# Gated cross-attention with a routed FFN: the last group in halves, the FFN's rstd applied late, a new interleaving

**Trace summary.** The page is one execution under the profiler, slowest core; times in us unless marked ns, Lnnn a source line. Parts: engine busy times, 40 slices in busy tenths (PEclk is TensorE's granted clock), DMA queues, the critical chain, the costliest instruction groups (busy, mean ns, idle before and its releaser), DMA issues.

```text
span 398.7 us, 7149 instructions; the slowest of 8 cores (396.8 to 398.7 us)
## 1 busy us (share of the span) xinstructions
PE 368.1 (92%) x2011; PEld 318.0 (80%) x2011; DVE 287.4 (72%) x427; ACT 227.6 (57%) x384; POOL 269.3 (68%) x206
## 2 busy tenths in 40 slices
PE   2499899999999999999999999999999999989746
PEld 1498789878998889878998899978998789767533
DVE  1587869974897469973897469973896589899432
ACT  3165449852786339752776349662876458958200
POOL 3405717977399948977499939976599869769610
PEclk9999999999999999999999999999999999999968
DMA  7953120013300060014200061015100020430000
GB/s 185 312 178 107 26 107 29 0 54 118 120 2 1 2 210 28 1 54 145 95 1 2 0 213 26 5 50 199 40 2 1 20 88 1 142 151 3 0 0 26
DMA packets 7718, 27.37 MB, mean 69 GB/s; under 512 B 1152, under 2 KB 3200, under 8 KB 5504
## 3 DMA queue, kind: packets, MB, share of 16 engines
q1 hardware_dynamic: 7680, 26.92, 20.3%
HBM read 26.65 MB, written 0.26 MB: 68 GB/s over the span
## 4 chain that ended last, share of the span: by engine, by line
PE 82%; DVE 6%; issue 4%; ACT 3%; DMA 2%; POOL 1%; SPq 1%; DVEq 0%; ACTq 0%; POOLq 0%
PE psum L1096 26%; PE psum L1097 25%; PE psum L1098 25%; PE psum L1140 4%; DMA x_in<-in_x 2%; DVE running_max L762 1%; PE psum L1416 1%; DVE ctx_lo L722 1%; DVE acc L821 1%; ACT scoresT L477 1%; POOL pT_lo L360 1%; DVE oT_lo L808 1%; ACT pT_hi L508 1%; PE psum L1411 1%; DVE psum L804 1%
## 5 line engine op out<-in xcount | busy, mean ns | idle before, releaser
L360 POOL TENSOR_TENSOR pT_lo<-scoresT,pT_hi 128x512 fp32r<-128x512 f32 (+1 forms) x104 | 132.3, 1299 | 60.2 <-ACT pT_hi L508 59.7
L477 ACT ACTIVATE scoresT<-psum 128x512 f32<-128x512 f32 (+1 forms) x104 | 59.2, 594 | 37.4 <-PE psum L1098 31.3
L762 DVE TENSOR_TENSOR running_max<-psum,running_max 128x512 f32<-128x512 f32 (+1 forms) x88 | 60.5, 688 | 17.6 <-ACT scoresT L477 13.4
L508 ACT ACTIVATE pT_hi<-scoresT 128x512 fp32r<-128x512 f32 (+1 forms) x104 | 62.9, 628 | 17.9 <-PE psum L1098 15.7
L774 DVE TENSOR_TENSOR scoresT<-scoresT,psum 128x1024 f32<-128x1024 f32 (+1 forms) x64 | 63.7, 1012 | 7.2 <-PE psum L1140 7.2
L492 ACT ACTIVATE scoresT<-scoresT 128x1024 f32<-128x1024 f32 (+1 forms) x64 | 57.1, 895 | 16.2 <-DVE scoresT L774 16.0
L790 DVE TENSOR_TENSOR psum<-psum,scoresT 128x512 f32<-128x512 f32 x88 | 61.0, 694 | 3.5
L1096 PE MATMUL psum<-ctx_hi,wk_lo 128*128 128x402 f32 (+1 forms) x128 | 46.6, 364 | 15.3 <-DVE ctx_lo L722 15.3
L1096 PE MATMUL psum<-wv_hi,ctx_lo 128*128 128x256 f32 (+1 forms) x208 | 58.7, 282 | 0.0
L1097 PE MATMUL psum<-wv_lo,ctx_hi 128*128 128x256 f32 (+1 forms) x208 | 58.4, 281 | 0.0
L1098 PE MATMUL psum<-wv_hi,ctx_hi 128*128 128x256 f32 (+1 forms) x208 | 58.4, 281 | 0.0
(11 more groups left out here) (131 smaller groups left out, 689.2 us busy)
## 6 DMA issues: line engine op xcount, KB each, us to landing
wq_raw<-in_Wq SPq DMA_DIRECT2D x8, 1024.0 KB, 5.9
wo_raw<-in_Wo SPq DMA_DIRECT2D x7, 1024.0 KB, 5.0
wk_raw<-in_Wk SPq DMA_DIRECT2D x8, 256.0 KB, 2.6
wv_raw<-in_Wv SPq DMA_DIRECT2D x4, 512.0 KB, 3.6
ctx_raw<-in_ctxT SPq DMA_DIRECT2D x4, 402.0 KB, 10.2
last_wo_raw<-in_Wo SPq DMA_DIRECT2D x1, 1024.0 KB, 7.8
WbT<-in_WbT SPq DMA_DIRECT2D x1, 1024.0 KB, 9.3
ctx_raw<-in_ctxT SPq DMA_DIRECT2D x4, 201.0 KB, 4.9
```

The lines of the kernel that those rows point to most:

```text
L360: pool.tensor_tensor(lo[0:n, :], sT[0:n, kt, :], f32(hi[0:n, :]), ALU.subtract)\
L477: act.activation(sT[0:n, kt, :], bank(kt % S_RING)[0:n, :], ACT.Copy).then_inc(s_ev, 1)
L508: act.activation(p_slot(g, kt)[0][0:n, :], sT[0:n, kt, :], ACT.Copy).then_inc(p_hi_s, 1)
L762: dve.tensor_tensor(rmax[0:n, :], bank(kt % S_RING)[0:n, :], so_far, ALU.max).then_inc(mx_s, 1)
```

**Old kernel.**

| what | value |
|---|---|
| time, median of 3 (lowest to highest) | 400.19 us (399.9 to 400.44) |
| the profiled execution: its own time | 400.2 us |
| its span on the slowest core (all cores 396.8 to 398.7) | 398.7 us |
| TensorE busy | 368.1 us, 92% |
| VectorE busy | 287.4 us, 72% |
| ScalarE busy | 227.6 us, 57% |
| GpSimd busy | 269.3 us, 68% |
| mean granted clock of the cores | 0.986 to 0.990 |

**Task.**

```python
x = x + tanh(g_xattn) * xattn(layernorm(x), ctx)   # 32 query heads, 8 key/value heads of 128, 1601 keys
x = x + tanh(g_ffn)   * ffn(layernorm(x))

def ffn(xf):                                        # xf: tokens x 512
    probs = softmax(xf @ W_router.T)                # 8 experts
    topk_p, topk_i = top_k(probs, 2)
    topk_p = topk_p / sum(topk_p)
    combine = sum(one_hot(topk_i, 8) * topk_p[..., None], axis=1)
    h = einsum('nd,erd->ner', xf, A_stack) * combine[..., None]     # rank 16
    return xf @ W_base.T + b_base + einsum('ner,eor->no', h, B_stack) * 2.0
```

**Patch.**

1. The last group's output is normalised, split and projected in halves. The normalisation writes to SBUF (`csum`) in two halves of 256 columns, each split by itself; the projection makes the left and right 256 columns of the output in two banks, with heads 0 and 1 for both ahead of heads 2 and 3. The accumulation and the statistics are made per half of the columns, and aggregated together. The scaled bias `tgbb` is computed before the last row inverse.
2. Ahead of the FFN's products only the mean is subtracted. rstd scales the argument of the router's exp, and the gate that multiplies the output (`tgr` = rstd * tanh gate). The order of the top two doesn't depend on a positive factor per token.
3. The lists of instructions of TensorE, VectorE, ScalarE and GpSimd of all group steps are interleaved anew; each list has the same operations for these groups as before.

```diff
+ def normalise_last(i):
+     half = slice(i * 2 * TOK, (i + 1) * 2 * TOK)
+     if i == 0:
+         dve.wait_ge(pv_mm, KT * KVH)
+         dve.wait_ge(rc_s, KVH)
+     dve.tensor_tensor(csum[:, half], pv_bank(KVH - 1)[:, half], rrow[:, half], ALU.mult)\
+        .then_inc(last_on, 1)
+ def last_o_hi_part(i):
+     half = slice(i * 2 * TOK, (i + 1) * 2 * TOK)
+     act.wait_ge(last_on, i + 1)
+     if i == 0:
+         act.wait_ge(o_mm, KVH - 1)
+     act.activation(oT[0][:, half], csum[:, half], ACT.Identity, bias=bv[:, KVH - 1:KVH])\
+        .then_inc(last_o_hi, 1)
+ def last_o_lo(i):
+     half = slice(i * 2 * TOK, (i + 1) * 2 * TOK)
+     dve.wait_ge(last_o_hi, i + 1)
+     dve.scalar_tensor_tensor(oT[1][:, half], csum[:, half], bv[:, KVH - 1:KVH], f32(oT[0][:, half]),
+                              ALU.add, ALU.subtract).then_inc(last_o_split, 1)
+ def project_last(i, h):
+     if h % 2 == 0:
+         pe.wait_ge(last_o_split, 1 + h // 2)
...
+     cols = slice(i * DM // 2, (i + 1) * DM // 2)
+     product(last_u(i), [o[:, h * TOK:(h + 1) * TOK] for o in oT], [w[:, h, cols] for w in wo7],
+             h == 0, h == GQ - 1, last_o_mm if h == GQ - 1 else None)
+ def accumulate_last(i):
+     half = slice(i * DM // 2, (i + 1) * DM // 2)
+     dve.wait_ge(last_o_mm, i + 1)
+     dve.scalar_tensor_tensor(acc[:, half], last_u(i), tg[:, 0:1], acc[:, half], ALU.mult, ALU.add)\
+        .then_inc(last_add, 1)
+     dve.wait_ge(last_add, i + 1)
+     dve.bn_stats(f_stats[:, 6 * i:6 * i + 6], acc[:, half]).then_inc(f_stat, 1)
...
+ gated_base_bias()
  row_inverse(g + 1)
- normalise(g + 1)
- o_lo(g + 1)
+ for i in range(0, 2):
+     normalise_last(i)
+ last_o_lo(0)
  accumulate(g)
- accumulate(g + 1)
- dve.wait_ge(bb_ld, 16)
- dve.tensor_scalar(tgbb[:, :], bb[:, :], tg[:, 1:2], None, ALU.mult).then_inc(f_bias, 1)
+ last_o_lo(1)
+ for i in range(0, 2):
+     accumulate_last(i)
...
- dve.wait_ge(o_add, KVH)
- step(dve.bn_stats(stats[:, :], acc[:, :]))
- step(dve.bn_aggr(mv[:, :], stats[:, :]))
+ dve.wait_ge(f_stat, 2)
+ step(dve.bn_aggr(mv[:, :], f_stats[:, :]))
+ dve.tensor_scalar(xn[:, :], acc[:, :], mv[:, 0:1], None, ALU.subtract).then_inc(f_xn_s, 1)
  dve.tensor_scalar(veps[:, :], mv[:, 1:2], EPS, None, ALU.add).then_inc(f_var, 1)
- dve.wait_ge(f_rstd, 1)
- dve.tensor_scalar(xn[:, :], acc[:, :], mv[:, 0:1], rstd[:, :], ALU.subtract, ALU.mult)\
-    .then_inc(f_xn_s, 1)
...
- act.activation(f_sm[:, 1:2], f_sm[:, 0:1], ACT.Exp).then_inc(f_ex, 1)
+ act.wait_ge(f_rstd, 1)
+ act.activation(f_sm[:, 1:2], f_sm[:, 0:1], ACT.Exp, scale=rstd[:, :]).then_inc(f_ex, 1)
...
  pool.tensor_tensor(rstd[:, :], veps[:, :], half_neg[:, :], ALU.pow).then_inc(f_rstd, 1)
+ pool.wait_ge(f_rstd, 1)
+ pool.tensor_tensor(tgr[:, :], rstd[:, :], tg[:, 1:2], ALU.mult).then_inc(f_tgr, 1)
  pool.wait_ge(f_bias, 1)
- pool.wait_ge(o_add, KVH)
+ pool.wait_ge(last_add, 2)
  pool.tensor_tensor(f_x1b[:, :], acc[:, :], tgbb[:, :], ALU.add).then_inc(f_x1b_s, 1)
...
- dve.scalar_tensor_tensor(f_o[:, :], bank(2), tg[:, 1:2], f_x1b[:, :], ALU.mult, ALU.add)\
+ dve.scalar_tensor_tensor(f_o[:, :], bank(2), tgr[:, :], f_x1b[:, :], ALU.mult, ALU.add)\
```

Of the new interleaving, the end of TensorE's list for the last two groups:

```diff
+        for kt in range(0, 2):
             values(g, kt)
         max_transposes(g + 1)
+        values(g, 2)
         max_spread(g + 1)
...
-        for h in range(0, 3):
+        project(g, 0)
+        values(g + 1, 6)
+        for h in range(1, 3):
             project(g, h)
-        for kt in range(6, 11):
+        for kt in range(7, 11):
             values(g + 1, kt)
...
         project(g, 3)
         for h in range(0, 4):
-            project(g + 1, h)
+            project_last_part(h)
```

More of the change, by code:

```diff
@@ L106, in build @@
     stats = sb("stats", [P, 6])
+    f_stats = sb("ffn_stats", [P, 12])
+    tgr = sb("tanh_gate_rstd", [P, 1])
     mv = sb("mean_var", [P, 2])
@@ L257, in u_bank, with last_u @@
     def u_bank(g):
-        return bank(7 if g < KVH - 1 else 6)
+        return bank(7)
+    def last_u(i):
+        return bank(6 + i, DM // 2)
     def p_slot(g, kt):
@@ L394, in _ @@
                 split_wo(g, 0)
-                for kt in range(0, 2):
+                for kt in range(0, 7):
                     p_lo(g, kt)
                 split_wo(g, 1)
-                for kt in range(2, 13):
+                for kt in range(7, 13):
                     p_lo(g, kt)
@@ L404, in _ @@
             else:
-                for kt in range(0, 6):
+                for kt in range(0, 7):
                     p_lo(g, kt)
                 split_wo(g, 0)
[L408 to L411, removed]
+                for kt in range(7, 10):
                     p_lo(g, kt)
                 split_wo(g, 1)
-                split_wq(g + 2, 1)
+                for kt in range(10, 13):
+                    p_lo(g, kt)
                 split_wk(g + 2)
+                for i in range(0, 2):
+                    split_wq(g + 2, i)
         g = KVH - 2
-        for i in range(0, 2):
-            split_wo(g, i)
-        for kt in range(0, 13):
+        p_lo(g, 0)
+        split_wo(g, 0)
+        for kt in range(1, 6):
+            p_lo(g, kt)
+        split_wo(g, 1)
+        for kt in range(6, 13):
             p_lo(g, kt)
@@ L559, in _ @@
                     exp(g, b)
+                k_hi(g + 1, 1)
+                exp(g, 2)
+                k_hi(g + 1, 2)
                 for kt in range(0, 2):
                     p_hi(g, kt)
[L562 to L565, removed]
+                k_hi(g + 1, 3)
+                p_hi(g, 2)
+                exp(g, 3)
+                for kt in range(3, 5):
                     p_hi(g, kt)
-                exp(g, 3)
+                exp(g, 4)
+                p_hi(g, 5)
+                v_hi((g + 1) // 2, 4)
+                p_hi(g, 6)
+                exp(g, 5)
+                p_hi(g, 7)
                 for kt in range(0, 2):
                     evict(g + 1, kt)
[L570 to L577, removed]
-                    p_hi(g, kt)
[L579 to L587, removed]
+                v_hi((g + 1) // 2, 5)
+                evict(g + 1, 2)
+                p_hi(g, 8)
+                exp(g, 6)
+                p_hi(g, 9)
+                exp(g, 7)
+                evict(g + 1, 3)
+                v_hi((g + 1) // 2, 6)
+                for kt in range(10, 13):
+                    p_hi(g, kt)
+                for kt in range(4, 6):
                     evict(g + 1, kt)
                 inverse_rows(g)
-                evict(g + 1, 7)
+                for kt in range(6, 8):
+                    evict(g + 1, kt)
                 o_hi(g)
@@ L595, in _ @@
                 q_copy(g + 1)
+                exp(g, 0)
+                p_hi(g, 0)
                 k_hi(g + 1, 0)
[L597 to L600, removed]
                 for b in range(1, 3):
                     exp(g, b)
-                k_hi(g + 1, 2)
-                for kt in range(1, 3):
+                p_hi(g, 1)
+                q_hi(g + 1)
+                k_hi(g + 1, 1)
+                for kt in range(2, 4):
                     p_hi(g, kt)
-                k_hi(g + 1, 3)
+                exp(g, 3)
                 evict(g + 1, 0)
-                p_hi(g, 3)
-                evict(g + 1, 1)
-                exp(g, 3)
                 for kt in range(4, 6):
                     p_hi(g, kt)
-                exp(g, 4)
-                p_hi(g, 6)
-                evict(g + 1, 2)
-                v_hi((g + 1) // 2, 0)
[L617 to L622, removed]
-                    evict(g + 1, kt)
[L624 to L629, removed]
+                k_hi(g + 1, 2)
+                for b in range(4, 6):
+                    exp(g, b)
+                for kt in range(1, 3):
+                    evict(g + 1, kt)
+                k_hi(g + 1, 3)
+                p_hi(g, 6)
+                evict(g + 1, 3)
+                p_hi(g, 7)
+                evict(g + 1, 4)
+                p_hi(g, 8)
+                exp(g, 6)
+                v_hi((g + 1) // 2, 0)
+                p_hi(g, 9)
+                evict(g + 1, 5)
+                exp(g, 7)
+                for kt in range(10, 13):
+                    p_hi(g, kt)
+                v_hi((g + 1) // 2, 1)
+                for kt in range(6, 8):
+                    evict(g + 1, kt)
+                v_hi((g + 1) // 2, 2)
+                for kt in range(8, 10):
                     evict(g + 1, kt)
@@ L648, in _ @@
             p_hi(g, kt)
+        q_hi(g + 1)
+        p_hi(g, 3)
         for c in range(1, 3):
@@ L658, in _ @@
         k_hi(g + 1, 3)
-        p_hi(g, 6)
+        for kt in range(6, 8):
+            p_hi(g, kt)
         v_hi((g + 1) // 2, 4)
-        for kt in range(2, 4):
-            evict(g + 1, kt)
-        for b in range(5, 7):
+        evict(g + 1, 2)
+        for b in range(5, 8):
             exp(g, b)
-        p_hi(g, 7)
-        exp(g, 7)
-        v_hi((g + 1) // 2, 5)
+        evict(g + 1, 3)
+        p_hi(g, 8)
         evict(g + 1, 4)
-        for kt in range(8, 10):
```

(193 more changed lines are left out.)

113 lines of the change are left out of this document (37 added, 76 removed).

**Effect.** New time over old: 0.9952, so close to no change.

The changed kernel takes 398.62 us (median of 12 runs, 397.89 to 399.53) against 400.22 us for the kernel before. The ratio is 0.9952 with an interval of 0.9937 to 0.9967: faster by 0.3 to 0.6%; the medians differ by 1.6 us. The profiled execution has a span of 397.0 us on its slowest core. That is core 1, where it was core 0 before.

What follows compares the result with a forecast made beforehand. The body was taken as TensorE-bound, the end as a serial chain: 1.0 + 2.8 + 0.7 - 0.3 = 4.2 us, plus 0.4 from the body's order, gave 395.6 us, range 393.0 to 398.6.

Steps and rivals of the forecast that it cites:

- its own four parts: Wait before xn's transpose: bias 0.3, half of accumulation and statistics 0.7, variance, power and handovers 1.1, subtraction 0.9; counted as 2.8 us.
- Failed step 1: Body, group steps: the new order of instructions was counted as 0.4 us gained.
- Its way to the other side: Body and FFN: interleaving starves TensorE 0.8 us per group step, clock low through FFN, ending near 402.5 us; slower 0.10.
- Failed step 2: Last group's normalisation: three passes in overlapping halves make the first half ready about 1.0 us earlier; halved matmuls the same work.
- Failed step 3: Last projection: a shorter gap may keep the clock up, 0 to 1.8 us, counted 0.7, less 0.3 in the FFN.

**Why the prediction was wrong.**

The forecast was 395.6 us, in a range of 393.0 to 398.6; 398.6 was measured. The direction and the main mechanism were right, and the sum was too large by 3 us.

**What made the kernel faster.** The main cause of the gain is that the FFN's rstd is no longer applied ahead of the products. From the end of the last projection to the first transpose of xn TensorE waited 4.8 us before and 2.2 after; on cores whose clock fell alike the stretch from the projection's start to the transpose became 2.65 us shorter (9.42 to 6.77), and 2.4 us on cores that kept the clock. The prediction had taken 2.8 us off for this wait; its own four parts (0.3, 0.7, 1.1 and 0.9) add up to 3.0. With rstd applied ahead of the products again and all else kept, the kernel took 400.55 us instead of 398.5, and that stretch was 1.88 us longer, where the prediction had 2.0 for it: the wait for GpSimd's power (0.82 us) and the meeting of VectorE's subtraction with GpSimd's addition (1.41 us instead of 0.49) came back. The halves of accumulation and statistics and the bias moved ahead, forecast at 1.0 us, are worth the other 0.5 to 0.8. From the first row maximum to the end the eight cores took 343.3 us on average before and 340.7 after: the new end gains about 3.1 us there, and the new order of the body takes 0.6 of them away. The medians of the slowest core differ by less, 1.6 us in the first set of runs and 2.3 in the second; the starts, told of below, blur them.

**Failed step 1: the order of the body, forecast as a gain of 0.4 us.** It is a loss. Between the first row maximum and the last row sum the kernel took 316.8 us before and 317.5 after, on all cores, and so did each old and each new order, whatever end it was joined to. With the new end and the old order the kernel took 396.64 us, 1.9 to 2.0 us under the changed kernel, inside the range. With the new order in the first six steps and the old one in the last, the stretch was 318.0 us: the six steps lose 1.2 us and the last gives 0.45 back. The prediction had read from TensorE's 49.64 of 50 us busy that a new order can return little and may lose as much, and then counted a gain nevertheless, with no row for it. Its way to the other side, 0.8 us lost in each of seven group steps, had the sign right; it was about 0.1 us a step. In the traces the loss is not in the waits. Between these marks TensorE's idle time fell from 4.05 to 3.33 us: the waits for the running maximum grew by 0.7 us, but those for a row maximum, for oT_lo and for the queries fell by more. Its busy time for the same 1746 matmuls grew from 312.72 to 314.19 us, and most of that is short pauses that count as busy: 62 matmuls against 49 started 0.06 to 0.15 us later behind the one before them than others of their kind, 5.3 us of lateness against 4.0. Why the new order has more of them stays open; no run took them away one by one.

**Failed step 2: the last group in halves, forecast as 1.0 us earlier.** The projection started 0.26 us earlier, counted from the last row sum. The estimate halved all three passes (normalisation, high part, low part). The first half of oT_lo was not halved: it took 0.78 us for 256 columns where 512 had taken 0.75, since the normalised output had moved to SBUF and GpSimd was splitting last_wo there. With the two normalised halves in PSUM instead it took 0.48 us and the projection started 0.34 us earlier still. Of what was missing beyond that, the rows show that ScalarE waited for the projection of the group before to finish, and that TensorE started 0.36 us behind oT_lo's end where it had been 0.26. That the halved matmuls are the same work, as the prediction assumed, held: at 2.4 GHz the projection took 3.08 us, and 3.02 before.

**Failed step 3: the clock, forecast as a net gain of 0.4 us.** TensorE's idle time ahead of the projection fell only from 2.12 to 1.84 us, not to the 1.1 that an earlier start by 1.0 us would have left, and on the deciding core the clock fell all the same: 0.50 from 379 to 382 us. The prediction had 4.6 us for the projection at the lower level and 2.8 at the higher; the rows of the cores that kept the clock show 3.02, so that 1.6 us were the most to be gained and not 1.8. The mechanism was right and its condition not met. With the halves in PSUM the idle time was 1.52 us, no core's clock fell in the projection in the profiled execution, and the kernel took 397.22 us, 1.3 less than the changed one beside it.

**What is left.** The stretches on the slowest cores add up to the 1.7 us by which the profiled spans differ: +0.80 start, +0.75 body, -0.26, -2.65 and -0.3. The start, untouched by the change, came out 0.8 us later on that core by chance: in a second profile of the same kernel it lay between 52.5 and 55.6 us on the eight cores. The starts also bear on another difference. The old order with the new end was faster than the changed kernel by 1.9 us in the median and by 1.4 to 1.7 in the mean of the cores, but its cores took 340.2 us on average from the first row maximum to the end, against 340.7 and 340.9 in two profiles of the changed kernel. So 0.6 to 0.7 us are the order's; the rest stands in no stretch behind the starts, and whether the four timed runs had lucky ones was not tested.

**What to carry to other kernels.**

In a serial end, ask of every scalar that is computed late whether it can be applied to something small or later: a positive factor per row passes through the products and leaves the order of a top-k alone, and here this took a GpSimd round trip off the path. Before a tile is moved from PSUM to SBUF, see what GpSimd does at that time. And judge a new order of instructions apart from the change it comes with: a body that is 99% busy can hardly gain from it, and a loss of 0.2% there is as large as a quarter of what this change gained at the end. The busy share alone does not tell: here the idle time fell and the body still got longer, so measure the stretch between two marks.

**What the runs showed of the hardware.**

**VectorE and GpSimd.** An instruction of VectorE whose inputs are both in SBUF was held up by a GpSimd instruction that reads SBUF, and ended 0.28 us after it: GpSimd's subtraction ended at 377.59 us (375.22 and 2.37) and oT_lo at 377.87, after 0.78 us; the other half of the same form, with GpSimd idle, took 0.47. With one input in PSUM it took 0.48 us inside the same GpSimd instruction. The subtraction of the mean with the scaling by rstd, of one SBUF input of 512 columns, took 1.40 us beside GpSimd's addition and ended 0.28 us after it, and 0.54 us with GpSimd idle. The Trainium skill, page "SBUF — State Buffer", section "Who interferes with whom", says that a VectorE instruction with two SBUF inputs contends with a GpSimd instruction that reads SBUF, and that the second to come is blocked until the first ends; the rows of oT_lo agree.

**The clock.** TensorE's idle time ahead of the last projection, and on how many cores of eight the projection then took 3.0 to 3.1 us, that is at 2.4 GHz, and not 4.2 to 4.6: after 2.12 us 2 cores (both kernels with the old end); after 1.90 us 3 cores (both kernels with the new end and the old last step); after 1.84 us 4 cores (the two profiles of the changed kernel, and the one with rstd ahead); after 1.52 us 8 cores (the halves in PSUM). The last 0.3 us of waiting went with a kernel 1.3 us faster. A core that kept the clock in the projection often paid part of it in the FFN: in the changed kernel the stretch from the first transpose to the store took 9.9 to 10.5 us on the four such cores, and 9.4 to 9.7 on the four where the clock had fallen early. On the four cores of the kernel with the halves in PSUM whose clock did not fall at all it took 8.7. The Trainium skill, page "TensorE: Matmul & The Clock Gate", section "What's actually happening", says that idling lowers the clock to 1.2 GHz and sustained work restores 2.4 GHz; the rows agree on both levels.

**The starts.** The time to the first row maximum, with the same instructions in all these kernels, was between 51.8 and 57.0 us on single cores. The metric takes the slowest of eight, so a difference of half a microsecond is better read between marks that lie behind the loads.
